# Zero multiplies on TensorE at the borders of stages, and own PSUM banks for keys and values, in a four-layer kernel on eight cores

## The chip, the cores and the metric

The program runs on the eight NeuronCores of one Trainium2 chip, which form two dies of four cores. Each core has the engines TensorE (PE), VectorE (DVE), ScalarE (ACT), GpSimd (POOL) and SyncE (SP), which here only issues DMAs, and each runs its own instruction stream; semaphores order them. The time is the device time of the slowest core in microseconds (us), and lower is better. TensorE's clock has two levels, 1.2 and 2.4 GHz; the profile gives the granted clock as a share of the higher one (0.5 or 1.0, and a value between for a stretch that holds both).

## The reference, cut to what matters

The input `x` is 2 batches of 1024 rows of 256 numbers. Four layers are each added to it:

```python
x = x + L0(x)   # attention, 16 heads of 64, one shared key/value head, cosine q and k, relative position bias
x = x + L1(x)   # mixture of 8 experts, 2 of them per row, and a shared expert
x = x + L2(x)   # attention without cosine; its bias is an input of 16 x 1024 x 1024
x = x + L3(x)   # as L0
# inside an attention layer
xn = ln(x, g);  q = xn @ Wq;  k, v = split(xn @ Wkv)
k, v = [null key; k], [null value; v]                  # one null key from the input cond_64
q, k = l2norm(q) * q_scale, l2norm(k) * k_scale        # L0 and L3 only
sim = q @ k.T * scale + [null_bias, bias];  causal and key masks
x_out = ln(softmax(sim) @ v reshaped to 1024 columns @ Wout, g_out)
```

All inputs are fp32. The products are taken in fp32 or as pairs of fp16 halves (a high and a low one), so that precision is kept.

## The kernel before, in words

Four cores share a batch. In layers L0 to L2 each core computes all 1024 rows of its batch (8 row tiles of 128); in L3 only its own two tiles. The program is a chain of stages, and each ends with a barrier of all engines (`Scope.close`), so nothing of the next stage begins before the slowest engine of this one is through. The stages are: tables (bias tables of L0 and L3); for an attention layer the projection (L0p, L2p, L3p), the attention itself (L0a, L2a, L3a) and the merge (L0m, L2m, L3m: transposes of the attention's output, product with Wout, layer norm, sum); and L1, the experts.

**The projection** (`project`, for L0p and L2p). PE transposes the normed rows (L949), ACT copies them out of PSUM (L851), and PE multiplies them with Wkv (L939) into `q_ps`, the banks that later hold the queries. ACT takes keys (L855) and values (L856) out of them, and only then may the queries' products begin: PE waits for `kv_taken`. The keys are split into halves (L738, L863, L864, L741), transposed by PE into `tr_ps` (L973, `turn_keys`) and placed by ACT (L869) and DVE (L747) in K1 and K2, which signals `emptied`.

In L0p (cosine) the query tiles come one after another: product (L963), norms on DVE and ACT, halves on ACT (L897) and DVE (L790), and fp16 transposes by PE (L992, `turn_q`), which wait for the low halves (`q_lo`). The null key's score of a tile is made by DVE (L802, L804).

In L2p (no cosine) the queries come in 8 pairs of heads of 1024 rows (`pair_products`, L1007): pair j uses `q_ps` if j is even and `tr_ps` if it is odd, and waits until pair j-2 has been read. ACT makes the high half of a pair (L911), DVE the low one (L810). SP, in its own program order, sends each pair off by DMA: pair 0 into the attention's first buffer (6 DMAs, L676 and L678), pairs 1 to 7 to DRAM (4 DMAs each, L674), and behind each pair one DMA that fetches a row of the bias (L236). Pair 0 goes into the buffer (`L_first_q` in the trace) that holds the halves of the keys until they have been transposed, so ahead of it SP waits for the two `emptied` signals of the placed keys:

```python
for j in range(PAIRS):
    if j == 0:
        for bank in range(2):
            sp.wait_ge(emptied[bank], 1)
    for ready, at_row, half in ((pair_split, 0, pair_hi), (pair_lo_ready, DH, pair_lo)):
        sp.wait_ge(ready, j + 1)
```

At the end of L2p, PE multiplies the 16 null-key columns for all tiles (L1034, 32 matmuls) and DVE makes the null scores NS of them (L832).

L3p (`project_own`) does the same for the two own tiles; there keys and values already have their own banks.

The functions that the change touches follow.

## Time and profile before

| what | us |
|---|---|
| median of 3 runs (all three: 994.8, 930.82, 906.05) | 930.82 |
| the profiled execution | 903.16 |
| its span (slowest core, core 2) | 901.4 |
| spans of the other cores | 889.9 to 899.1 |

| start of a stage's first matmul on core 2 | us |
|---|---|
| L0p, L0a, L0m | 65.78, 135.68, 329.80 |
| L1, L2p, L2a | 373.43, 481.66, 526.88 |
| L2m, L3p, L3a, L3m | 728.23, 774.50, 807.52, 883.38 |

PE is busy for 87% of the span, DVE for 81%, ACT for 65%. These shares are means over stages with different limits, so the stages are read one by one. The mean granted clock of core 2 is 0.942, and that of the other cores 0.938 to 0.946. The row of the page that gives the granted clock in 40 slices is at 9 or below where stages change and inside projections, and at full speed in most of the attention. Times in the trace are counted from the span's start.

### The profile page before, as it was taken

Reading aid. Unit: us, or ns where it says so; the run is one execution under the profiler, and the core shown is the slowest. Engines: PE = TensorE matmul, PEld = TensorE weight load, DVE = VectorE, ACT = ScalarE, POOL = GpSimd, SP = SyncE. Lnnn points to the kernel's source line nnn. Section 1 sums busy time; section 2 is a strip of 40 time slices with the busy share of each in tenths; the row PEclk is TensorE's granted clock in tenths of the full one; section 3 lists DMA queues with packets and bytes.
Section 4 is the critical chain, followed back from the end, with each engine's and each line's share of the span. In section 5 each row is a group of like instructions: output and inputs, shape, how many; then the busy total and the mean of one; then the engine's idle time right before and its main releaser. Section 6 shows DMA issues by size and latency. Waiting matters only on the chain. (4 is left out here: it accounts for less than half of the span.)

```text
span 901.4 us, 21793 instructions; the slowest of 8 cores (889.9 to 901.4 us)
## 1 busy us (share of the span) xinstructions
PE 783.8 (87%) x8084; PEld 606.2 (67%) x8084; DVE 729.0 (81%) x1594; ACT 586.2 (65%) x1276; POOL 251.6 (28%) x443
## 2 busy tenths in 40 slices
PE   5768859999999979689996988999999988657995
PEld 2325436788888869468885467788888878435775
DVE  7855878999999968576695468899999969576994
ACT  2345768999999956121103368999999942357992
POOL 0900001234443323280000003144443326001650
PEclk9889978999999999799998989999999999769997
DMA  5011234465432200200003749777677320116530
GB/s 131 0 25 31 70 94 119 113 141 124 132 84 84 43 1 1 59 0 1 1 1 105 204 115 261 231 235 226 230 240 230 115 57 2 47 48 169 167 109 12
DMA packets 75817, 91.43 MB, mean 101 GB/s; under 512 B 31620, under 2 KB 53024, under 8 KB 75712
## 3 DMA queue, kind: packets, MB, share of 16 engines
q1 hardware_dynamic: 74672, 89.00, 34.9%
q8 instruction: 64, 1.05, 0.5%
q10 hardware_dynamic: 1040, 1.05, 0.4%
q14 instruction: 41, 0.34, 0.1%
HBM read 79.89 MB, written 9.35 MB: 99 GB/s over the span
## 5 line engine op out<-in xcount | busy, mean ns | idle before, releaser
L1567 DVE CUSTOM_DVE_ANT_0 L2a_prob<-L2a_s_ps,L_bias,NS 128x512 f32<-128x512 f32 (+7 forms) x128 | 101.6, 811 | 8.7 <-PE L2a_s_ps L1506 6.9
L1567 DVE CUSTOM_DVE_ANT_0 L0a_prob<-L0a_s_ps,L_bias,NS 128x512 f32<-128x512 f32 (+7 forms) x128 | 101.4, 811 | 4.2 <-PE L0a_s_ps L1506 4.2
L1605 ACT ACTIVATE L2a_prob<-L2a_prob,L2a_ext 128x512 f32<-128x512 f32 (+7 forms) x128 | 98.6, 772 | 6.3 <-DVE L2a_ext L1567 6.1
L1518 PE MATMUL L0a_t_ps<-ident,L0a_prob 128*128 128x128 f32 x576 | 101.1, 281 | 0.5 <-ACT L0a_prob L1605 0.5
L1605 ACT ACTIVATE L0a_prob<-L0a_prob,L0a_ext 128x512 f32<-128x512 f32 (+7 forms) x128 | 98.7, 772 | 4.1 <-DVE L0a_ext L1567 3.9
L1518 PE MATMUL L2a_t_ps<-ident,L2a_prob 128*128 128x128 f32 x576 | 100.4, 280 | 0.5 <-ACT L2a_prob L1605 0.5
L1576 DVE SCALAR_TENSOR_TENSOR L2a_pT_lo<-L2a_t_ps,L2a_pT_hi 128x512 f16<-128x512 f32 x144 | 94.7, 685 | 3.1 <-ACT L2a_pT_hi L1614 2.9
L1576 DVE SCALAR_TENSOR_TENSOR L0a_pT_lo<-L0a_t_ps,L0a_pT_hi 128x512 f16<-128x512 f32 x144 | 94.8, 685 | 2.9 <-ACT L0a_pT_hi L1614 2.7
L1614 ACT ACTIVATE L2a_pT_hi<-L2a_t_ps 128x512 f16<-128x512 f32 x144 | 83.4, 590 | 5.2 <-PE L2a_t_ps L1518 4.0
L1614 ACT ACTIVATE L0a_pT_hi<-L0a_t_ps 128x512 f16<-128x512 f32 x144 | 81.9, 587 | 2.3 <-PE L0a_t_ps L1518 1.4
L1518 PEld LDWEIGHTS L0a_t_ps<-ident,L0a_prob 128*128 128x128 f32 x576 | 65.6, 142 | 5.9 <-ACT L0a_prob L1605 1.0
L1534 PE MATMUL L2a_o_ps<-V,L2a_pT_hi 128*128 128x64 f16 x576 | 65.8, 193 | 4.1 <-issue 2.6
L1534 PE MATMUL L0a_o_ps<-V,L0a_pT_hi 128*128 128x64 f16 x576 | 65.7, 193 | 2.2 <-ACT L0a_o_sb L1624 0.7
L1518 PEld LDWEIGHTS L2a_t_ps<-ident,L2a_prob 128*128 128x128 f32 x576 | 64.8, 141 | 1.6 <-ACT L2a_prob L1605 1.2
L1536 PE MATMUL L2a_o_ps<-V,L2a_pT_lo 128*128 128x64 f16 x576 | 65.7, 193 | 0.0
L1535 PE MATMUL L2a_o_ps<-V,L2a_pT_hi 128*128 128x64 f16 x576 | 65.7, 193 | 0.0
L1536 PE MATMUL L0a_o_ps<-V,L0a_pT_lo 128*128 128x64 f16 x576 | 65.6, 193 | 0.0
L1535 PE MATMUL L0a_o_ps<-V,L0a_pT_hi 128*128 128x64 f16 x576 | 65.6, 193 | 0.0
L1502 PE MATMUL L2a_s_ps<-K,L_first_q 128*128 128x512 f16 x192 | 62.7, 331 | 3.2 <-PEq L105 1.6
L1502 PE MATMUL L0a_s_ps<-K,L_first_q 128*128 128x512 f16 x192 | 62.2, 333 | 3.0 <-PEq L105 2.2
L1506 PE MATMUL L2a_s_ps<-K,L_first_q 128*128 128x512 f16 x192 | 62.5, 330 | 0.0
L1506 PE MATMUL L0a_s_ps<-K,L_first_q 128*128 128x512 f16 x192 | 61.2, 332 | 0.0
(487 smaller groups left out, 2390.3 us busy)
## 6 DMA issues: line engine op xcount, KB each, us to landing
L_bias<-table SPq DMA_DIRECT2D x32, 512.0 KB, 4.8
L_bias<-in_fside_16xSxS SPq DMA_DIRECT2D x16, 512.0 KB, 7.1
L_first_q<-qT SPq DMA_DIRECT2D x28, 256.0 KB, 3.9
L_bias<-in_fside_16xSxS SPq DMA_DIRECT2D x16, 448.0 KB, 6.0
L_bias<-in_fside_16xSxS SPq DMA_DIRECT2D x16, 384.0 KB, 7.3
qT<-O SPq DMA_DIRECT2D x10, 512.0 KB, 3.8
L_bias<-in_fside_16xSxS SPq DMA_DIRECT2D x16, 320.0 KB, 4.8
L_bias<-in_fside_16xSxS SPq DMA_DIRECT2D x16, 256.0 KB, 4.1
```

Of the source, the lines that this page charges most:

```text
L1502: pe.matmul(out[:, c:c + w], q1[b][:, r * P:(r + 1) * P], K1[:, keys + c:keys + c + w], start=True, stop=False)
L1506: last = pe.matmul(out[:, c:c + w], q2[b][:, r * P:(r + 1) * P], K2[:, keys + c:keys + c + w], start=False, stop=True)
L1518: last = pe.transpose(t_ps[bank][:, j * P:(j + 1) * P], prob[u % 2][:, i * P:(i + 1) * P], ident[:, :])
L1534: pe.matmul(sums, hi, v_hi, start=c == 0, stop=False)
L1535: pe.matmul(sums, hi, v_lo, start=False, stop=False)
L1536: last = pe.matmul(sums, lo, v_hi, start=False, stop=c == key_tiles[r] - 1)
L1567: v.tensor_tensor_reduce(out=prob[par][:, at:at + n], in0=score_tile(p), in1=src, scale=unscale, scalar=NS[:, u, r:r + 1], op0=ALU.add, op ...
L1576: v.scalar_tensor_tensor(out=pT_lo[slot][:, :], in0=t_ps[bank][:, :], scalar=P_SCALE, in1=pT_hi[slot][:, :], op0=ALU.mult, op1=ALU.subtrac ...
L1605: a.activation(prob[par][:, at:at + n], prob[par][:, at:at + n], ACT.Exp, bias=ext[par][:, r:r + 1], scale=-1.0, accum_out=rsum[u % 3][:, ...
L1614: a.activation(pT_hi[slot][:, :], t_ps[bank][:, :], ACT.Copy, scale=P_SCALE).then_inc(hi_ready, 1)
```

## The change

First, a matmul of 128x128 fp16 zeros with 128x512 zeros (`keep_warm`), whose result nobody reads, is issued n times at the places of the list. The zeros are made by POOL at the very start.

- L0p and L2p: 6 at the start; L0p also 16 and 12 ahead of the last two `turn_q`, before their wait for `q_lo`, and 8 at the end
- L0a, L2a, L3a: 7 at the end
- L0m: 10 ahead of each of the last two transposes for the experts; L2m: 4 ahead of each of the last two `pick_own`
- L1: 5 at the end
- L3p: 5 at the start, 9 ahead of the first `turn_q`, 7 at the end

Second, in L0p and L2p keys and values get two PSUM banks of their own (`kv_ps`), which also take the transposes of the keys. PE no longer waits for `kv_taken` ahead of the first query product. ACT takes keys and values in 4 pieces (L0p) or 6 (L2p) instead of 2.

Third, in L2p Wkv is widened by the null key's 16 columns (144 instead of 128), so that the 32 matmuls at the end go, and DVE makes NS right after the keys' product, in three instructions, ahead of ACT's first piece. `turn_keys` goes from behind pair 0 to behind pair 2, and the placing of the keys from ahead of pair 0's halves to behind those of pair 2; the steps of the values move later by two pairs. In L0p the null scores move from DVE to POOL.

```diff
+def keep_warm(pe, zeros, out, n):
+    for _ in range(n):
+        pe.matmul(out, zeros[:, 0:P], zeros[:, :], start=True, stop=True)
...
+    wide = 2 * DH + (0 if cosine else H)
+    kv_banks = [kv_ps[:, 0, :], kv_ps[:, 1, :]] + ([] if cosine else [tr_ps[:, 0, :]])
...
+            if not cosine:
+                v.wait_ge(kv_product, 1)
+                for part in kv_parts:
...
+                last.then_inc(null_done, 1)
             keys()
             largest_value()
-            place_keys()
...
             a.wait_ge(kv_product, 1)
-            kv = q_ps[:, :].rearrange("p (t n) -> p t n", t=NT)
-            a.activation(k_raw[:, :, :], kv[:, :, 0:DH], ACT.Copy)
-            a.activation(v_raw[:, :, :], kv[:, :, DH:2 * DH], ACT.Copy).then_inc(kv_taken, 1)
+            if not cosine:
+                a.wait_ge(null_done, 1)
+            for raw, at_col in ((k_raw, 0), (v_raw, DH)):
+                for part in kv_parts:
+                    first, n, _ = part
+                    last = a.activation(raw[:, first:first + n, :], kv_of(part, at_col, at_col + DH), ACT.Copy)
+            last.then_inc(kv_taken, 1)
...
             def turn_q(t):
+                keep_warm(pe, keep["zeros16"], kv_ps[:, 0, :], {NQ - 2: 16, NQ - 1: 12}.get(t, 0))
                 pe.wait_ge(q_lo, t + 1)
...
                 pair_products(0)
-                turn_keys()
+                pe.wait_ge(kv_taken, 1)
                 for j in range(1, PAIRS):
                     pair_products(j)
-                    if j == 1:
+                    if j == 2:
+                        turn_keys()
+                    if j == 3:
                         turn_value()
-                    if j == 3:
+                    if j == 5:
                         spread_value()
-                for t in range(NT):
-                    for k in range(KD):
-                        last = pe.matmul(x_ps[:, 1, t * H:(t + 1) * H], ...
-                last.then_inc(null_product, 1)
```

PE in L2p, from the keys' products to the stage's end. `L2p_q_ps` and `L2p_tr_ps` are the two places of the pairs, four rows of 512 columns for each of two contraction halves; the transposes of `L_first_q` are `turn_keys`, those of `L2p_vmx` the step of the largest value. Before:

```order
L939 MATMUL L2p_q_ps<-Wkv,L2p_xT 128x128 x6
L1007 MATMUL L2p_q_ps<-L2p_xT,Wq 128x512 x4
L973 MATMUL L2p_tr_ps<-ident,L_first_q 128x128 x16
L1007 MATMUL L2p_tr_ps<-L2p_xT,Wq 128x512 x4
L979 MATMUL L2p_x_ps<-ident,L2p_vmx 1x128
L1007 MATMUL L2p_q_ps<-L2p_xT,Wq 128x512 x4
```

The same place now:

```order
L978 MATMUL L2p_kv_ps<-Wkv_null,L2p_xT 128x144 x2
L978 MATMUL L2p_tr_ps<-Wkv_null,L2p_xT 128x144 x4
L1041 MATMUL L2p_q_ps<-L2p_xT,Wq 128x512 x4
L1041 MATMUL L2p_tr_ps<-L2p_xT,Wq 128x512 x4
L1041 MATMUL L2p_q_ps<-L2p_xT,Wq 128x512 x4
L1012 MATMUL L2p_kv_ps<-ident,L_first_q 128x128 x16
L1041 MATMUL L2p_tr_ps<-L2p_xT,Wq 128x512 x4
L1018 MATMUL L2p_x_ps<-ident,L2p_vmx 1x128
```

The transposes of the keys stood between pair 0 and pair 1 and now stand between pair 2 and pair 3.

ACT in L2p, from the last copies of transposed rows on; `O` holds the halves of the pairs, `K` the placed keys. Before:

```order
L855 ACTIVATE L2p_k_raw<-L2p_q_ps 128x512
L856 ACTIVATE L2p_v_raw<-L2p_q_ps 128x512
L863 ACTIVATE L_first_q<-L2p_k_raw 128x8x64
L864 ACTIVATE L_first_q<-L2p_k_raw 128x8x64
L869 ACTIVATE K<-L2p_tr_ps 128x1024
L911 ACTIVATE O<-L2p_q_ps 128x1024
L911 ACTIVATE O<-L2p_tr_ps 128x1024
```

Now:

```order
L891 ACTIVATE L2p_k_raw<-L2p_kv_ps 128x192 x2
L891 ACTIVATE L2p_k_raw<-L2p_tr_ps 128x128
L891 ACTIVATE L2p_v_raw<-L2p_kv_ps 128x192 x2
L891 ACTIVATE L2p_v_raw<-L2p_tr_ps 128x128
L899 ACTIVATE L_first_q<-L2p_k_raw 128x8x64
L900 ACTIVATE L_first_q<-L2p_k_raw 128x8x64
L947 ACTIVATE O<-L2p_q_ps 128x1024
L947 ACTIVATE O<-L2p_tr_ps 128x1024
L947 ACTIVATE O<-L2p_q_ps 128x1024
L905 ACTIVATE K<-L2p_kv_ps 128x1024
```

The copy that signals `emptied` for the first bank stood ahead of the high half of pair 0 and now stands behind that of pair 2; DVE's copy of the second bank moves likewise behind its third low half. SP's program is the same as before, its wait for both signals still ahead of pair 0.

PE at the end of L0p now; before, the rows named zeros were not there and the three groups of 16 transposes stood in a row. `L0p_xT_k` holds the halves of a query tile.

```order
L1032 MATMUL L0p_tr_ps<-ident,L0p_xT_k 128x128 x16
L113 MATMUL L0p_kv_ps<-zeros 128x512 x16
L1032 MATMUL L0p_tr_ps<-ident,L0p_xT_k 128x128 x16
L113 MATMUL L0p_kv_ps<-zeros 128x512 x12
L1032 MATMUL L0p_tr_ps<-ident,L0p_xT_k 128x128 x16
L113 MATMUL L0p_kv_ps<-zeros 128x512 x8
```

The zeros stand in PE's order ahead of the transposes that wait for the low halves, and the last eight ahead of the barrier.

## Rows read from the trace of the kernel before

**Rows 1.** Windows, core 2: busy us per engine (instructions), granted clock, DMA.
```profile
core 2: us, PE busy (x) PEld busy (x) DVE busy (x) ACT busy (x) POOL busy (x), PEclk, DMA share, GB/s
124.20:141.30 17.10, 8.84 (x50) 5.95 (x51) 9.75 (x17) 9.30 (x17) 0.00 (x0) 0.51 0.35 92
329.00:332.40 3.40, 2.60 (x13) 2.63 (x14) 0.06 (x1) 0.56 (x1) 0.00 (x0) 0.54 0.00 0
332.40:335.80 3.40, 2.35 (x18) 2.11 (x18) 2.45 (x2) 2.01 (x3) 1.02 (x1) 0.96 0.02 5
796.60:810.30 13.70, 7.91 (x47) 5.09 (x47) 9.78 (x26) 6.66 (x13) 1.80 (x1) 0.51 0.31 78
882.00:892.20 10.20, 8.09 (x37) 7.71 (x37) 2.97 (x5) 3.33 (x3) 0.00 (x0) 0.51 0.00 0
```

**Rows 2.** Timeline of PE, L1 start: start, duration, line, operation [idle before].
```profile
375.29 0.63 PE L1953 MATMUL L_pg<-expert_xT_lo,expert_w_hi 128*128 128x512 f32 x1
...
379.55 0.63 PE L1954 MATMUL L_pu<-expert_xT_hi,expert_w_lo 128*128 128x512 f32 x1
```

**Rows 3.** Timeline of PE, L0a: the first matmuls at the higher clock.
```profile
142.59 0.38 PE L1506 MATMUL L0a_s_ps<-K,L_first_q 128*128 128x512 f16 x1
142.81 0.38 PE L1502 MATMUL L0a_s_ps<-K,L_first_q 128*128 128x512 f16 x1
```

**Rows 4.** Timeline of PE, L0p start.
```profile
68.61 0.64 PE L949 MATMUL L0p_x_ps<-ident,L0p_xn 128*128 128x128 f32 x2
...
69.87 0.38 PE L949 MATMUL L0p_x_ps<-ident,L0p_xn 128*128 128x128 f32 x2
...
70.53 0.38 PE L949 MATMUL L0p_x_ps<-ident,L0p_xn 128*128 128x128 f32 x2
```

**Rows 5.** Timeline of PE, L0p end: the last two turns.
```profile
126.10 1.89 PE L992 MATMUL L0p_tr_ps<-ident,L0p_xT_k 128*128 128x128 f16 x16 [4.68 <-DVE L0p_xT_k L790]
131.58 1.89 PE L992 MATMUL L0p_tr_ps<-ident,L0p_xT_k 128*128 128x128 f16 x16 [3.59 <-DVE L0p_xT_k L790]
```

**Rows 6.** Waits of DVE, 135 to 142 us: total, times, longest.
```profile
DVE L0a_prob L1567 <- PE L0a_s_ps L1506: 4.2, 3, 2.7
```

**Rows 7.** Timeline of PE, L0m start.
```profile
329.80 3.32 PE L1753 MATMUL L0m_t_ps<-ident,O 128*128 128x128 f32 x16 [2.98 <-PEq L105]
```

**Rows 8.** Timeline, L2p: PE, and the last DVE row of the largest value.
```profile
490.85 3.67 PE L1007 MATMUL L2p_q_ps<-L2p_xT,Wq 128*128 128x512 f32 x8 [1.27 <-ACT L2p_v_raw L856]
...
494.36 1.06 PE L973 MATMUL L2p_tr_ps<-ident,L_first_q 128*128 128x128 f16 x16
...
494.95 0.16 DVE L754 TENSOR_TENSOR L2p_vmx<-L2p_vmx 128x1 f32<-128x1 f32 x1
...
496.29 3.67 PE L1007 MATMUL L2p_tr_ps<-L2p_xT,Wq 128*128 128x512 f32 x8 [0.87 <-DVE K L747]
...
521.01 4.30 PE L1034 MATMUL L2p_x_ps<-w_null,L2p_xT 128*128 128x16 f32 x32
```

**Rows 9.** Timeline of SP, L2p: its first DMA, the eighth, and the last.
```profile
497.04 0.50 SPq L676 DMA_DIRECT2D L_first_q<-O  x1
...
501.41 2.39 SPq L674 DMA_DIRECT2D qT<-O  x4
...
524.68 0.58 SPq L236 DMA_DIRECT2D L_bias<-in_fside_16xSxS  x1
```

**Rows 10.** Groups by line, ACT and DVE in L2p: the halves of pairs.
```profile
L911 ACT ACTIVATE O<-L2p_tr_ps 128x1024 f16<-128x1024 f32 x4 | 4.1, 1024 | 10.3 <-PE L2p_tr_ps L1007 10.3
L810 DVE SCALAR_TENSOR_TENSOR O<-L2p_tr_ps,O 128x1024 f16<-128x1024 f32 x4 | 4.9, 1225 | 9.5 <-ACT O L911 9.5
```

**Rows 11.** Timeline of PE, L3p: first query product, first turn, largest value.
```profile
776.63 5.18 PE L1319 MATMUL L3p_q_ps<-Wq,L3p_xT 128*128 128x512 f32 x8
...
796.96 1.86 PE L1328 MATMUL L3p_tr_ps<-ident,L3p_xT_k 128*128 128x128 f16 x16
800.42 0.37 PE L1352 MATMUL L3p_x_ps<-ident,L3p_vmx 128*1 128x128 f32 x1 [1.60 <-DVE L3p_vmx L1190]
```

More of the change, by code:

```diff
@@ L615, in project, with kv_of @@
     tr16 = tr_ps[:, :, :].bitcast(F16)
+    kv_ps = ps("kv_ps", [P, 2, ONE_BANK])
+    kv16 = kv_ps[:, :, :].bitcast(F16)
+    wide = 2 * DH + (0 if cosine else H)
+    kv_banks = [kv_ps[:, 0, :], kv_ps[:, 1, :]] + ([] if cosine else [tr_ps[:, 0, :]])
+    per_bank = ONE_BANK // wide
+    kv_parts = [(first, min(per_bank, NT - first), kv_banks[first // per_bank]) for first in range(0, NT, per_bank)]
+    def kv_of(part, a, b):
+        first, n, bank = part
+        return bank[:, 0:n * wide].rearrange("p (t n) -> p t n", n=wide)[:, :, a:b]
     ones_made = sem("ones_made")
@@ L693, in _ @@
             pool.memset(q2[DH:P, :, :], MASK).then_inc(ones_made, 1)
+            if cosine:
+                pool.wait_ge(ones_made, 1)
+                pool.wait_ge(nks_ready, 1)
+                for t in range(NQ):
+                    wait(pool, null_done, t)
+                    pool.wait_ge(q_taken, t + 1)
+                    pool.wait_ge(rn_ready, t + 1)
+                    pool.tensor_tensor(ns[:, :], null_raw[:, t % 2, :], rn[:, t % 2, :], ALU.mult).then_inc(null_sum, 1)
+                    pool.wait_ge(null_sum, 2 * t + 1)
+                    pool.tensor_scalar(ns[:, :], ns[:, :], nks[:, 3:4], None, ALU.mult).then_inc(null_sum, 1)
+                    pool.wait_ge(null_sum, 2 * t + 2)
+                    pool.tensor_tensor(NS[:, :, t], ns[:, :], nb[:, :], ALU.add).then_inc(null_done, 1)
         @block.vector
@@ L746, in place_keys @@
                 v.wait_ge(turned[1], 1)
-                v.tensor_copy(K2[:, :], tr16[:, 1, :]).then_inc(emptied[1], 1)
+                v.tensor_copy(K2[:, :], kv16[:, 1, :]).then_inc(emptied[1], 1)
             def largest_value():
@@ L868, in place_keys @@
                 a.wait_ge(turned[0], 1)
-                a.activation(K1[:, :], tr16[:, 0, :], ACT.Copy).then_inc(emptied[0], 1)
+                a.activation(K1[:, :], kv16[:, 0, :], ACT.Copy).then_inc(emptied[0], 1)
             def take_q(t):
@@ L937, in keys_and_values_of @@
                 place = key_place(t)
+                out = kv_banks[place // per_bank][:, at(place % per_bank, wide)]
                 for k in range(KD):
-                    last = pe.matmul(q_ps[:, at(place, P)], xT_k[:, k, at(place, P)], Wk[:, k, :], start=k == 0, stop=k == KD - 1)
+                    last = pe.matmul(out, xT_k[:, k, at(place, P)], keep["w"]["Wkv_null"][:, k, 0:wide],
+                                     start=k == 0, stop=k == KD - 1)
                 if t == NT - 1:
                     last.then_inc(kv_product, 1)
+            keep_warm(pe, keep["zeros16"], tr_ps[:, 1, :], 6)
             KV_LAG = 2
@@ L972, in turn_keys @@
                     for n in range(NT):
-                        last = pe.transpose(tr16[:, half, at(n, P)], k_halves[:, half, n, :], ident16[:, :])
+                        last = pe.transpose(kv16[:, half, at(n, P)], k_halves[:, half, n, :], ident16[:, :])
                     last.then_inc(turned[half], 1)
@@ L995, in pair_products @@
             def pair_products(j):
-                if j == 0:
-                    pe.wait_ge(kv_taken, 1)
-                else:
-                    for bank in range(2):
-                        pe.wait_ge(emptied[bank], 1)
                 wait(pe, pair_lo_ready, j - 1)
@@ L1732, in pick_own @@
                     pe.wait_ge(keep["own_in"], 16)
+                if t >= tiles - 2:
+                    keep_warm(pe, keep["zeros16"], t_ps[:, 0, 0:ONE_BANK], 4)
                 wait(pe, added, t + 1)
@@ L1740, in turn_x @@
             def turn_x(t):
+                if t >= tiles - 2:
+                    keep_warm(pe, keep["zeros16"], t_ps[:, 0, 0:ONE_BANK], 10)
                 wait(pe, added, t + 1)
```

63 lines of the change are left out of this document (35 added, 28 removed).

## The prediction

> **What bounds the kernel now.** I read the spans and clocks of the cores first: all eight are alike, core 2 is the slowest, and at a mean granted clock of 0.942 it lacks 0.058 of 901.4 us at full speed, which at half clock means some 104 us spent at 1.2 GHz. Then the table of starts: the program is a chain of eleven stages with a barrier behind each, so a change at the borders is worth what the first wait of the next stage loses, and no more. Then the windows around the borders [rows 1], for where the low clock stands: from 124.2 us, where PE waits in L0p, into L0a; at the start of L0m; from the end of L3p into L3a; from the end of L3a into L3m. PE is busy for about half of the first and third and for most of the last. Last the timelines of L2p, where the change reorders work: PE takes pair 1 from 496.29 us on, the others behind it, and last 4.30 us of null columns [rows 8], while SP sends its DMAs from 497.04 to 525.26 us, so both end within a microsecond of each other [rows 9].
>
> The sum is made against the profiled execution, 903.16 us, with 1.8 us around its span. That execution is 0.3% below the fastest of the runs shown and 27.7 us below their median.
>
> **The price of the zeros.** The nearest row is the attention's fp16 matmul of the same shape: 0.22 us from start to start at the higher clock [rows 3], and 0.43 us at the lower (ten steps from 375.29 to 379.55 us) [rows 2]. So 16 zeros take 3.5 or 6.8 us, 12 take 2.6 or 5.1, nine 1.9 or 3.9, eight 1.7 or 3.4.
>
> **L0p.** At the start a tile's step is 1.26 us at the lower clock and 0.66 at the higher [rows 4]. PE is idle before, which covers the six zeros; two steps can become short, so the gain lies between 0 and 1.2 us, and I take 0.9, since nothing but the clock distinguishes the steps. At the end PE waits 4.68 and 3.59 us for the low halves [rows 5]; 16 and 12 zeros fit at the higher clock. The last turn may gain 0.4 (half of what 16 transposes in 1.89 us could), the eight zeros behind it cost some 0.3, as 2.2 us lie between its end and L0a's first matmul: together -0.1, between -0.9 and +1.7. The null scores that leave DVE I take at nothing, since DVE waits for ACT's high half in every tile; without that cover they would be a gain of some tenths. The four pieces for k and v stand ahead of a chain on ACT that also holds back the first query tile, so the earlier product is worth nothing.
>
> **L0a, L0m, L1.** At the start of L0a DVE waits 4.2 us in three waits for scores, of which 2.7 is the first, the border itself [rows 6]. At the higher clock at most the other 1.5 go: -1.4, at worst 0. L0m begins with 16 transposes in 3.32 us [rows 7]; half of that time could go, but the first product needs the first eight and then two other engines, so -0.9. In L1 twelve matmuls at 0.43 could run at 0.22, -2.5; but between the last zeros and them lie the router's small steps, so I take half, -1.2.
>
> **L2p, where I expect a loss.** Before, the keys' product ended at 489.6 us (490.85 less the wait of 1.27), and PE's wait for k and v went with it [rows 8]. Now: up to three shorter steps at the start, 0.6 each by L0p's rows [rows 4], of which I take -1.6; 32 matmuls an eighth wider, 0.11 us each (0.66 for six), +0.4. So E, the product's end, is 488.4. From here:
>
> - k and v: before E+1.3; now three NS instructions and six pieces in a row, +1.1 (between +0.5 and +2): E+2.4.
> - the keys' chain and the largest value on DVE took 4.3 us from there (490.85 to 495.11) [rows 8]: E+6.7. Only then comes the low half of pair 0, 1.2 us [rows 10]: E+7.9. Pair 2 waits for it; pairs take 3.5, so PE would have been there at E+7.0.
> - pair 2 ends at E+11.4, the keys' transposes at E+12.5. ACT's high half of pair 2 ends at E+12.4, DVE's low half at E+13.6, and the copy of K2, 0.9 as before (from the transposes' end to pair 1), at E+14.5.
>
> Only this copy lets SP go, since its wait for `emptied` stands ahead of pair 0: 503.0 instead of 497.04 us. Behind it 42 DMAs are queued (7, then 7 times 5). When SP was not waiting, seven took 4.37 us, 0.62 each [rows 9]; 42 take 26.2, to 529.2 us. Before it ended at 525.26. PE, freed of the 4.30 us of null columns, is through with the pairs at about E+29.7, 518 us, and waits for nothing but the barrier: **the work that goes from PE was hidden by SP, and SP starts 6 us later.** +4.0, between +2.5 and +5.5. L2a begins at the low clock as before, since PE is idle even longer: 0.
>
> **L2m, L3p, L3a, L3m.** L2m begins as L0m, -0.9. In L3p the first eight products take 5.18 us where the same shape took 3.67 [rows 8, 11]: -1.5, between -0.3 and -2. The nine zeros stand on PE directly ahead of the first turn at 796.96; behind it PE waited 1.60 us [rows 11], which covers most of 1.9, and the turns get shorter: +0.2, between -0.8 and, at the lower clock, +2.2. L3a as L0a, -1.2. In L3m PE is busy for 8.09 of 10.2 us at the low clock [rows 1]; half of that, 4 us, is the bound; the first matmuls and the steps of DVE and ACT between leave -2.0.
>
> **Sum:** -0.9 -0.1 -1.4 -0.9 -1.2 +4.0 -0.9 -1.5 +0.2 -1.2 -2.0 = -5.9, so 897.3 us, predicted as 897, 0.7% faster. Two per cent, 18 us, is what a measurement of this kernel can tell from no change.
>
> **A rule against half of the gains.** In L0m PE did nothing but 16 fp32 transposes from 329.80 us on, and the granted clock went from 0.54 in the first 3.4 us to 0.96 in the next [rows 1, 7]. The Trainium skill ("TensorE: Matmul & The Clock Gate", Part 4) says that transposes do not count as PE being busy in the way that raises the clock; by it the zeros at stage starts that are followed by transposes would have to raise the clock alone. This trace disagrees for fp32 transposes, so the sum keeps these gains; the rule remains a rival.
>
> **The rivals.**
>
> 1. SP keeps up. If the keys' placing came earlier than I reckon, SP could start with the low half of pair 0 at E+7.9, 496.3 us, and its 26.2 us would end at 522.5, -2.7 instead of +4.0: 890.6 us. For it: PE, ACT and DVE end by 521. Against: ACT and DVE have the copies behind pair 2's halves in their own order, and SP has its wait ahead of pair 0, whose buffer holds the keys' halves until then. 0.1.
> 2. The clock terms come at their good ends (L1 -2.5, L3m -4, L3p -2 and -0.8, the others as bounded): some 6 us more, 891, and with the first rival 885. 0.12.
> 3. Transposes do not raise the clock: the gains at the starts of L0p, L2p, L0m, L2m and L3m, 6.3 us, are lost: 903.6. 0.08.
> 4. The other side: zeros do not raise the clock, or not before their burst is over, and run at 0.43 us themselves. Then 11.6 us of gains are lost, and the zeros stick out of their waits: 16 by 2.1, twelve by 1.5, eight by 1.7, nine by 2.1 more than counted. -5.9 +11.6 +7.4 = +13.1: 916 us, slower. It decides as soon as more than half of the clock terms fail. For it: the clock already fell at 124.2 us although 16 transposes stood between the two waits; against: in L1 and L0a matmuls of exactly this shape brought the clock back [rows 2, 3]. 0.08.
> 5. Every low stretch costs half its length. The rows speak against: the four main windows hold 44.4 us [rows 1], and my terms that lie in them come to 5.4, since PE waits there or others do. The Trainium skill (same page, "HAM oscillation") reckons a throttled time's cost as half of it; by that all 104 us would be worth 52, and the time with L2p's loss 855. 0.02.
>
> The forecast itself has 0.6. Its own range, from the bounds of the large terms (the clock's -5 to +6, L2p's +-1.5), is 891 to 904. The range that holds 8 in 10 takes in the first three rivals at the lower side and half of the fourth at the upper; there it also takes in that the runs shown lie up to their median 27.7 us above the profiled one: 886 to 923. Faster by over 2% (below 885): half of rival 2 and rival 5, 0.09. Slower by over 2%: the upper end of rival 4, 0.04. Within: 0.87.
>
> **What would show it.** The granted clock at 1.0 at the starts of L0m, L2m, L3m and L1, and still 0.5 at that of L2a; a step of 0.66 us from the first tiles of L0p and L2p on; the last turns of L0p no later than their low halves; PE's pairs ending 2 to 3 us earlier, with SP's first DMA near 503 us and its last at 529, and L2p's barrier waiting for SP; L3p unchanged in length between 794 and 804. The forecast is wrong if SP's DMAs do not follow one another at 0.62 us, or if the zeros are seen at 0.43 us ahead of the turns.

## The result: 2.05% slower, by spells of a lower clock

The changed kernel took 925.89 us (median of four runs, 918.77 to 928.71); the kernel before, beside it, 919.31 (906.05 to 994.8). The ratio is 1.0205, with an interval of 1.0166 to 1.0243. This ratio, like those further down, leaves out a run over 1.5% above the fastest of its kernel or with one die over 1% longer than the other at a lower clock; so it sets 906.05 and 907.8 of the kernel before against all four runs of the changed kernel. The interval reaches from below 2% to above it. The forecast was 897 us, with 886 to 923 as its range, so the time lies above the range and the sign is wrong.

First come the spans and clocks of the cores. This is the list of cores of the changed kernel: span and mean granted clock.

```profile
core 0: 926.9 us, clock 0.907
core 2: 903.0 us, clock 0.942
core 4: 924.7 us, clock 0.910
core 6: 890.3 us, clock 0.968
core 7: 893.9 us, clock 0.966
```

Before, all eight cores were alike. Now they fall into pairs: cores 6 and 7 are shorter than seven of before's eight and have the higher clock that the zeros were to bring (0.966 against 0.942); cores 0 and 1, and 4 and 5, are 30 us longer at a clock below that of before; 2 and 3 lie between. The same program ran on all of them, and of the 36 us between core 0 and core 6, 29 lie in L0p, L0a, L2p and L2a. The clock over the whole span of core 0, a digit for each fortieth of it, shows what is different there (from the page of the profile, tenths of full speed):

```profile
PEclk9987888888999999899998878888999999879999
```

There are two stretches of seven and eight tenths, from L0p into L0a and from L2p into L2a, where PE has dense matmuls. The windows give the number. First core 0 (busy us of PE, PEld, DVE, ACT and POOL with the instructions, granted clock, DMA share, GB/s), then core 6:

```profile
80.60:232.40 151.80, 146.50 (x1417) 104.69 (x1416) 123.46 (x244) 122.53 (x256) 40.75 (x71) 0.81 0.41 98
240.00:330.00 90.00, 89.58 (x1312) 73.42 (x1311) 90.00 (x203) 88.08 (x211) 33.74 (x60) 1.00 0.30 70
541.40:659.30 117.90, 117.02 (x1470) 96.13 (x1471) 101.77 (x222) 102.59 (x230) 34.13 (x60) 0.81 0.69 199
```
```profile
80.60:232.40 151.80, 139.59 (x1618) 102.19 (x1617) 133.58 (x271) 132.47 (x289) 44.16 (x79) 0.99 0.42 112
541.40:659.30 117.90, 116.67 (x1750) 97.62 (x1749) 115.08 (x258) 114.28 (x267) 45.02 (x76) 1.00 0.80 245
```

In the first 151.80 us the trace has 1417 matmuls of core 0 and 1618 of core 6. Core 0's granted clock is 0.81 in both parts of that window (80.6 to 135 us and 135 to 232 us), so it is no mean of full and half speed; and at 240 us, amid the same stage, it is back at 1.00. So the clock has a third level here, 0.81 of 2.4 GHz, beside the two that the prediction reckoned with. I call such a stretch a spell. In this profile and the others that show one, a long spell lies on two neighbouring cores together (0 and 1, 2 and 3, 4 and 5, or 6 and 7); here cores 2 and 3 have theirs from 776 us on, in L3p and L3a. In L0a the matmuls themselves are longer in it (groups by line, 150 to 225 us, core 0 and then core 6; mean ns behind the busy time):

```profile
L1539 PE MATMUL L0a_s_ps<-K,L_first_q 128*128 128x512 f16 x34 | 14.8, 436 | 0.0
```
```profile
L1539 PE MATMUL L0a_s_ps<-K,L_first_q 128*128 128x512 f16 x39 | 14.8, 381 | 0.0
```

In stages, L0a of core 0 takes 203.2 us instead of core 6's 193.4, and L2a 212.7 instead of 197.6; L0p, most of it in the first spell, is 2.7 us longer, and L2p, in the second, 1.5. One spell costs some 12 to 17 us here, and core 0 has two.

The Trainium skill ("TensorE: Matmul & The Clock Gate", Part 1, the peak-current limiter) states a level of 13/16, 0.81, for a whole die once three of its cores run dense matmuls, held while the load lasts. The level agrees with the rows; the extent in this profile does not: in the window 80.60 to 232.40 us core 2 has 0.98 beside core 0's 0.81 on the same die, and on core 0 the clock came back while L0a went on. The measurement decides. Runs in which a whole die is slow exist too: in seven of 115 later runs of the kernel before (975 to 993 us) all four cores of one die have a mean clock of 0.78 to 0.85. No trace of such a run was kept.

**Without spells.** Cores 6 and 7 had none, so their stages can be held against before's (from the first matmul of a stage that is not a zero to that of the next, L3m to the end of the span; before: median of eight cores). Measured is the mean of cores 6 and 7 less before, beside the prediction's term:

| stage | before | after, cores 6 / 7 | measured | predicted |
|---|---|---|---|---|
| L0p | 69.9 | 69.6 / 69.7 | -0.3 | -1.0 |
| L0a | 194.1 | 193.4 / 192.6 | -1.1 | -1.4 |
| L0m | 43.6 | 42.9 / 42.9 | -0.7 | -0.9 |
| L1 | 107.3 | 106.3 / 107.0 | -0.7 | -1.2 |
| L2p | 45.3 | 48.1 / 47.7 | +2.7 | +4.0 |
| L2a | 198.2 | 197.6 / 198.1 | -0.3 | 0 |
| L2m | 45.6 | 43.0 / 43.5 | -2.3 | -0.9 |
| L3p | 32.3 | 33.7 / 33.8 | +1.4 | -1.3 |
| L3a | 79.1 (73.8 to 84.3) | 79.2 / 79.6 | not to be seen | -1.2 |
| L3m | 16.4 | 15.1 / 15.1 | -1.4 | -2.0 |

The sum is -2.7 us without L3a, against -5.9 predicted with it. From L0p's first matmul to the end, cores 6 and 7 take 828.9 and 829.9 us and before's cores 832.8 (median), 3.4 less. (Core 6's own span is 8 us below that of core 6 before, but 4 of these lie ahead of L0p, whose start varies between 61 and 67 us from core to core in both profiles.)

### The profile page after: what moved, and what is told of

It reads as the page before. It is cut to its first block and busy times, and to the rows that moved or that the text cites. A ratio compares the mean times of both kernels' runs of the same rounds, so it can differ in the third digit from the quotient of the medians.

```text
span 926.9 us, 21997 instructions; the slowest of 8 cores (890.3 to 926.9 us)
## 1 busy us (share of the span) xinstructions
PE 837.4 (90%) x8175; PEld 632.0 (68%) x8175; DVE 725.4 (78%) x1579; ACT 594.4 (64%) x1282; POOL 266.3 (29%) x468
## 5 line engine op out<-in xcount | busy, mean ns | idle before, releaser
L1555 PE MATMUL L2a_t_ps<-ident,L2a_prob 128*128 128x128 f32 x576 | 107.9, 296 | 0.0
L1555 PE MATMUL L0a_t_ps<-ident,L0a_prob 128*128 128x128 f32 x576 | 106.7, 294 | 0.0
L1653 ACT ACTIVATE L2a_pT_hi<-L2a_t_ps 128x512 f16<-128x512 f32 x144 | 84.5, 592 | 11.9 <-PE L2a_t_ps L1555 10.7
L1653 ACT ACTIVATE L0a_pT_hi<-L0a_t_ps 128x512 f16<-128x512 f32 x144 | 83.5, 591 | 7.0 <-PE L0a_t_ps L1555 4.9
L1539 PE MATMUL L2a_s_ps<-K,L_first_q 128*128 128x512 f16 x192 | 67.1, 353 | 8.7 <-PEq L105 8.2
L1555 PEld LDWEIGHTS L0a_t_ps<-ident,L0a_prob 128*128 128x128 f32 x576 | 68.8, 148 | 5.9 <-issue 0.8
L1571 PE MATMUL L2a_o_ps<-V,L2a_pT_hi 128*128 128x64 f16 x576 | 69.1, 198 | 1.3 <-ACT L2a_o_sb L1663 0.6
L1571 PE MATMUL L0a_o_ps<-V,L0a_pT_hi 128*128 128x64 f16 x576 | 68.6, 197 | 1.8 <-ACT L0a_o_sb L1663 0.7
L1555 PEld LDWEIGHTS L2a_t_ps<-ident,L2a_prob 128*128 128x128 f32 x576 | 69.5, 149 | 0.7
L1572 PE MATMUL L2a_o_ps<-V,L2a_pT_hi 128*128 128x64 f16 x576 | 68.6, 197 | 0.0
L1573 PE MATMUL L2a_o_ps<-V,L2a_pT_lo 128*128 128x64 f16 x576 | 68.6, 197 | 0.0
L1572 PE MATMUL L0a_o_ps<-V,L0a_pT_hi 128*128 128x64 f16 x576 | 68.1, 196 | 0.0
L1573 PE MATMUL L0a_o_ps<-V,L0a_pT_lo 128*128 128x64 f16 x576 | 68.1, 196 | 0.0
L1543 PE MATMUL L2a_s_ps<-K,L_first_q 128*128 128x512 f16 x192 | 67.2, 354 | 0.0
L1539 PE MATMUL L0a_s_ps<-K,L_first_q 128*128 128x512 f16 x192 | 64.8, 347 | 1.8 <-PEq L105 0.9
L1543 PE MATMUL L0a_s_ps<-K,L_first_q 128*128 128x512 f16 x192 | 64.0, 347 | 0.0
```

What stands on the lines that cost most here:

```text
L1539: pe.matmul(out[:, c:c + w], q1[b][:, r * P:(r + 1) * P], K1[:, keys + c:keys + c + w], start=True, stop=False)
L1543: last = pe.matmul(out[:, c:c + w], q2[b][:, r * P:(r + 1) * P], K2[:, keys + c:keys + c + w], start=False, stop=True)
L1555: last = pe.transpose(t_ps[bank][:, j * P:(j + 1) * P], prob[u % 2][:, i * P:(i + 1) * P], ident[:, :])
L1571: pe.matmul(sums, hi, v_hi, start=c == 0, stop=False)
L1572: pe.matmul(sums, hi, v_lo, start=False, stop=False)
L1573: last = pe.matmul(sums, lo, v_hi, start=False, stop=c == key_tiles[r] - 1)
```

## The experiments

Two theories stood at the start. One: the changed instructions make the kernel slower by themselves (L2p, L3p, the zeros in the way). The other: the stages behave much as predicted, and the time is set by how many pairs of cores fall into a spell. The first runs take the change apart, the later ones repeat it on three further chips, since the chips differ. A number that helps: in each run the mean clock of a core tells its spells, since each takes some 0.033 from it (before 0.94, 0.91, 0.88; change 0.966, 0.935, 0.91 for none, one, two). "Pairs" below are the pairs of cores with a spell, of all pairs in all runs, counted by this mean; "ratio" is to the kernel before on the same chip.

| kernel | chip | ratio | interval | median us (runs) | pairs |
|---|---|---|---|---|---|
| e1_no_zeros | 4 | 1.0063 | 1.0043 to 1.0082 | 912.17 (9) | 0 of 36 |
| e2_zeros_alone | 4 | 0.9869 | 0.9814 to 0.9924 | 895.43 (4) | 2 of 16 |
| e3_no_start_zeros | 4 | 0.9967 | 0.9945 to 0.9989 | 903.87 (10) | 2 of 40 |
| e4_start_zeros_only | 4 | 1.0038 | 1.0016 to 1.0060 | 909.07 (10) | 0 of 40 |
| before | 4 | | | 906.36 (24) | 2 of 96 |
| e5_change_again | 9 | 1.0011 | 0.9931 to 1.0091 | 913.55 (12) | 20 of 48 |
| e6_keys_early | 9 | 0.9922 | 0.9833 to 1.0011 | 907.38 (13) | 23 of 52 |
| e7_keys_early_no_nine | 9 | 0.9933 | 0.9882 to 0.9984 | 906.29 (14) | 22 of 56 |
| e8_zeros_no_nine | 9 | 0.9906 | 0.9839 to 0.9973 | 920.22 (14) | 22 of 56 |
| e9_keep_first_wait | 9 | 0.9826 | 0.9737 to 0.9915 | 897.35 (6) | 4 of 24 |
| e10_change_third | 9 | 1.0026 | 0.9976 to 1.0077 | 912.52 (12) | 22 of 48 |
| e11_no_zeros_in_L0p | 9 | 0.9993 | 0.9938 to 1.0047 | 912.95 (14) | 14 of 56 |
| e12_no_zeros_again | 9 | 1.0085 | 1.0028 to 1.0141 | 920.26 (12) | 17 of 48 |
| before, two sets | 9 | | | 909.69 (35), 913.48 (28) | 65 of 252 |
| e13_change_first_wait | 11 | 0.9936 | 0.9894 to 0.9977 | 904.95 (14) | 13 of 56 |
| e14_best_no_L0p_zeros | 11 | 0.9897 | 0.9854 to 0.9940 | 902.01 (12) | 14 of 48 |
| e15_best_again | 11 | 0.9885 | 0.9821 to 0.9950 | 898.69 (6) | 8 of 24 |
| e16_change_fourth | 11 | 0.9997 | 0.9944 to 1.0049 | 912.90 (14) | 24 of 56 |
| before | 11 | | | 912.95 (29) | 34 of 116 |
| e17_first_wait_again | 12 | 0.9948 | 0.9889 to 1.0006 | 898.38 (12) | 6 of 48 |
| e18_change_fifth | 12 | 1.0021 | 0.9978 to 1.0064 | 909.55 (12) | 11 of 48 |
| before | 12 | | | 912.01 (23) | 20 of 92 |

### The zeros and the rest, apart (e1, e2, e3, e4)

e1 has the change without a single zero; e2 is the kernel before with the zeros alone, in a bank of their own; e3 drops the zeros at the starts of L0p, L2p and L3p; e4 keeps these alone.

```diff
@@ e1, keep_warm
-    for _ in range(n):
+    for _ in range(0):
@@ e2, the kernel before, project (and the same zeros as the change elsewhere)
+    z_ps = ps("z_ps", [P, ONE_BANK])
...
+            keep_warm(pe, keep["zeros16"], z_ps[:, :], 6)
@@ e3, project and project_own
-            keep_warm(pe, keep["zeros16"], tr_ps[:, 1, :], 6)
-            keep_warm(pe, keep["zeros16"], kv_ps[:, 0:ONE_BANK], 5)
@@ e4, all others, as
-                keep_warm(pe, keep["zeros16"], kv_ps[:, 0, :], 8)
```

> The changed kernel with every zero multiply left out; own banks, wide products and the later placing of keys stay. In the changed kernel's trace the granted clock stood at 0.81 for 152 us from L0p on and again for 118 us in L2a, on four of the eight cores, while cores 6 and 7 never had it and ended at 890 to 894 us. Theory A (the zeros bring this: they lift the clock, so the cores enter the dense fp32 products at full speed): no core at a mean clock under 0.93 here, 0.81 nowhere in the trace, and the time is that of before plus L2p's loss of about 4 us and less some tenths, 905 to 909. Theory B (the reordered products bring it): two or more cores at about 0.91 and 918 to 929 us, as with the zeros. Theory C (it comes to any kernel by chance): some runs with it, some without, here as in the kernel before.

> The kernel before with all zero multiplies of the change at the same places (into a PSUM bank of their own in L0p and L2p), and nothing else of the change. Theory A: 0.81 in the trace, cores at about 0.91, 918 to 930 us. Theory B: none of it; the clock gains alone without L2p's loss, so the forecast's -9.9 against the profiled 903: 893 us. Theory C: mixed runs.

> The changed kernel without the zeros at the starts of the three projections (6, 6 and 5); all others stay. If it is the full clock at the start of the projections that lets the dense products draw too much (A, narrow), 0.81 goes and the time is about 900. If any zeros do it (A, wide), or the reordering (B), it stays, 918 to 929.

> The changed kernel with the zeros at the starts of the three projections alone. A, narrow: 0.81 as with all zeros, 918 to 930. A, wide, with the cause in the other zeros: none, about 903. B: 0.81 here too.

On this chip long spells are rare in any kernel, so the four can be compared as work. They are not free of 0.81, though: in all four profiles cores 0 to 3 have stretches of 2 to 11 us of it in L2p or just ahead of it, and in e2 that stage takes 46.2 us on cores 0 and 1, which end last, and 43.1 to 44.1 on cores 4 to 7. No profile shows whether the kernel before has them on this chip. The reordering alone costs 0.6% (e1), the zeros alone gain 1.3% (e2, four runs), some 12 us. Held against e1, the zeros that do not stand at starts gain 1.0% (e3) and those at the starts 0.25% (e4, whose interval touches that of e1). Nothing here is near 2% slower. The change itself did not run on this chip; its repeats follow.

### The change again (e5, e10, e16, e18)

The kernel is the change itself, on other chips; there is no edit.

> The changed kernel itself, more often. Without the start zeros it ran at 903.9 us and showed 0.81 only in spells of 3 to 7 us; with all of them its first four runs stood at 919 to 929, with pairs of cores at a mean clock of 0.91. Theory C (the long 0.81 was the lot of those four runs): most runs here at 897 to 902, since the parts alone gave +0.6% and -1.3%, and few or none above 915. Theory D (start zeros and reordered products together bring it, neither alone): nearly all runs again at 918 to 930 with two or more cores under 0.93.

> The changed kernel beside the two others. Its cores that show no 0.81 end at 889 to 898 us, as before in both earlier profiles. Each spell of 0.81 on a pair of cores costs that pair 13 to 14 us, so a run without one shows 897 to 901, with one 909 to 915, with two 919 to 929. If the change brings the spells (D), it has more of them per run than the kernel before and than the one without zeros here; if they come from the chip alone (C), the same number.

> The changed kernel as control on the same chip: 897 to 901 us in a run without a spell, 909 to 917 with one per pair, spells on some 4 in 10 pairs, if the chip is like the last two.

> The changed kernel as its partner: a spell on over 4 in 10 pairs if the gap brings them, the same share as its partner if not.

In 50 runs the four ratios are 0.9997 to 1.0026: the same as before, not 2% slower. Sorted by the largest number of spells on a pair, the change took 900.65 us with none (5 runs), 912.3 with one (40); the kernel before 903.8 (36 runs) and 913.0 (56). So without spells the change is 0.3% faster, in line with the stages above. Pair by pair it is the same: where neither core had a spell, the longer of the two ended at 896 to 897 us in the change and at 899 to 900 us in the kernel before (medians of each set on the three chips). But 77 of the change's 200 pairs had a spell, against 119 of 460 of before beside it, and 45 of its 50 runs at least one, against 79 of 115. The excess is not on every chip: 42 of 96 against 65 of 252 on chip 9, 24 of 56 against 34 of 116 on chip 11, and 11 of 48 against 20 of 92 on chip 12, where over 4 in 10 were expected of e18 if the idle time described below brings them. The first four runs, by the same count, had 13 spells on 9 of 16 pairs; in three of them a pair had two, and these are the three between 924.8 and 928.7 us. A number like the first result's is rare: 5 of the 50 runs had a pair with two spells or more. The two runs of before that the first ratio counts, 906.05 and 907.8, lie among its runs without a spell here (899.9 to 907.8), so that ratio held runs with spells against runs without.

### L2p: the keys earlier (e6), and without the nine zeros (e7)

The prediction's mechanism for L2p is that SP stands ahead of pair 0 and waits for a copy behind pair 2's halves. e6 turns the keys a pair earlier and places them first; e7 does that and drops the nine zeros ahead of L3p's first turn.

```diff
@@ e6, DVE's and ACT's order of pairs (two places)
-                    if j == 2:
+                    if j == 0:
@@ e6, PE
-                    if j == 2:
+                    if j == 1:
@@ e7, e6 and project_own
-            keep_warm(pe, keep["zeros16"], x_ps[:, 0, :], 9)
```

> The changed kernel with the transposes of the keys behind pair 1 instead of pair 2 and their placing behind the halves of pair 0. If SP's start is what L2p's end hangs on, SP's first DMA comes 18.1 us after the stage's start instead of 23.0, its last ends at about 44.3 instead of 49.3, and L2a begins 5 us earlier; the time falls by 5 us against the changed kernel in the same state of the clock. If the pairs or the barrier set the end, nothing changes. On 0.81: D expects it here too, C not.

> As the one before, and without the nine zeros ahead of the first turn in L3p. The changed kernel's L3p is 35.2 us where the kernel before had 33.2 to 34.3, though its start is faster. If the nine zeros stand in the way of the first turn there, L3p gets 1.5 to 2 us shorter; if they pay by the clock behind them, L3a's start gets as much longer and the time stays.

SP's timeline in L2p (start, duration, line, operation), the first and the last DMA of the 42, of the change on core 6, then of e6 on core 0:

```profile
494.18 0.50 SPq L699 DMA_DIRECT2D L_first_q<-O  x1
...
519.89 0.58 SPq L243 DMA_DIRECT2D L_bias<-in_fside_16xSxS  x1
```
```profile
491.72 0.50 SPq L699 DMA_DIRECT2D L_first_q<-O  x1
...
517.42 0.59 SPq L243 DMA_DIRECT2D L_bias<-in_fside_16xSxS  x1
```

Both rows stand 25.7 us apart from first to last start: the queue takes 26.3 us, and only its start counts. From the stage's start (the small memset ahead of it) the first DMA is at 23.1 us in the change and at 17.5 in e6; L2a begins 5.6 us earlier. Pairs without a spell ended at 890.6 us (median) instead of 896 to 897. So L2p is explained, and the order of the keys is worth 6 us by itself. The nine zeros: L3p takes 33.3 us in e6 and 32.7 in e7 (medians of eight cores, which lie 1 to 2 us apart), so they cost some 0.7 us, less than the 1.5 to 2 expected. Spells were as frequent as in the change.

### Zeros alone, without the nine (e8)

```diff
@@ e2 without
-            keep_warm(pe, keep["zeros16"], x_ps[:, 0, :], 9)
```

> The kernel before with the zeros alone, without the nine in L3p. The zeros alone gave 895.4 us. By the same reasoning 893.5 to 894 if the nine cost more than they bring, 895 to 896 if not. On 0.81: D expects only short spells, C the same share of runs as in all others.

The two runs without a spell took 890.8 and 893.3 us, the first the fastest of what had run so far; but 22 of 56 pairs had spells, against 29 of 140 of the kernel before beside it, and the median of all is 920.22. So spells were as frequent as in the change without any of the reordering. On the nine zeros e8 says nothing: it ran on another chip than e2, and L3p takes 33.5 us in its profile and 33.2 in that of e2.

### The wait ahead of L0p's first query product (e9, e13, e15, e17)

The prediction held the earlier product for worth nothing. The timeline of PE in L0p says otherwise: the change on core 6, then e13 (the change with the wait put back) on core 0:

```profile
67.81 3.60 PE L1002 MATMUL L0p_q_ps<-Wq,L0p_xT 128*128 128x512 f32 x8
...
74.78 1.37 PE L1012 MATMUL L0p_kv_ps<-ident,L_first_q 128*128 128x128 f16 x16 [3.01 <-DVE L_first_q L774]
75.94 5.07 PE L1002 MATMUL L0p_q_ps<-Wq,L0p_xT 128*128 128x512 f32 x8
```
```profile
70.37 3.67 PE L1004 MATMUL L0p_q_ps<-Wq,L0p_xT 128*128 128x512 f32 x8 [1.39 <-ACT L0p_v_raw L891]
...
75.78 1.07 PE L1014 MATMUL L0p_kv_ps<-ident,L_first_q 128*128 128x128 f16 x16 [1.39 <-DVE L_first_q L774]
76.68 3.65 PE L1004 MATMUL L0p_q_ps<-Wq,L0p_xT 128*128 128x512 f32 x8
```

With the wait gone the product starts earlier, but the keys do not: two idle times of 1.39 us become one of 3.01, and behind it the granted clock stands at half. The window on core 6:

```profile
75.10:78.50 3.40, 3.40 (x17) 1.96 (x15) 2.88 (x6) 1.97 (x2) 1.35 (x1) 0.54 0.00 0
```

The second product then takes 5.07 us instead of 3.65 and ends 1.6 us later, counted from the stage's first transpose (61.40 and 62.32 us). A wait on PE that was taken away was replaced by one about as long as both in sum, and it cost the clock. e9 (with e7's edits) and e13 (the change alone) put it back; e15 is e9 again, e17 is e13 again.

```diff
@@ project, PE, ahead of the query products
+                if t == 0:
+                    pe.wait_ge(kv_taken, 1)
```

> As the keys placed early without the nine zeros, and in L0p PE waits for k and v again ahead of the first query product. In all kernels with the reorder PE then idles some 3 us ahead of the keys' transposes, the granted clock shows 0.5 for 3.4 us from there, and the second query tile comes 1.7 us later than in the kernel with zeros alone (22.7 against 20.8 us after the stage's start). If the early product is what opens this gap, the 0.5 goes, L0p is 71.5 us instead of 72.9, and the time falls by 1.5. If the smaller pieces for k and v or POOL's null scores are it, L0p stays at 72.9.

> The changed kernel with one line of before put back: in L0p PE waits for k and v ahead of the first query product. On cores without a spell of 0.81 L0p falls from 72.9 to 71.3 us and the time by 1.5. On spells: so far a pair of cores had one in 42 of 96 cases in the changed kernel, in 65 of 252 in the kernel before, and in 4 of 24 with this wait and the keys placed early. If the gap and the half clock of 3.4 us ahead of the second query product bring the spells, they fall here to the number of before or under it; if they come with the zeros in L0p, they stay at some 4 in 10.

> The kernel with the first wait kept, the keys placed early and without the nine zeros, once more, since it had only six runs: 890 to 892 us where no pair has a spell, 902 to 905 with one; faster than before by 1.2% or more in both kinds of run taken alone.

> The changed kernel with the wait for k and v kept in L0p, once more: 898 us without a spell, 903 to 906 with one. In the last call 13 of its 56 pairs had a spell and 24 of 56 in the changed kernel beside it. If the gap ahead of the second query product is what makes spells more frequent, the same again: a share under 3 in 10 here, over 4 in 10 in the changed kernel. If that was chance, equal shares.

Put back in the change, the wait gives ratios of 0.9936 and 0.9948 on two chips where the change itself has 0.9997 and 1.0021. Pairs without a spell end at 894.0 and 893.8 us, instead of 896.7: some 3 us, of which L0p gives 1.6 (68.0 us without a spell, instead of 69.6). The rest is spells: 13 of 56 pairs against 24 on one chip, 6 of 48 against 11 on the other. Of what was expected of the second comparison, under 3 in 10 with the wait and over 4 in 10 without, the first half came and the second did not. With all three edits the kernel is at 0.9826 and 0.9885 of the one before: **897 and 899 us, 1.2 to 1.7% faster than the kernel before, in six runs each.**

Does the drop to half clock lead to the spell? In e16's profile, core 4, the two stand in a row (windows as above):

```profile
75.90:79.30 3.40, 3.40 (x12) 1.78 (x10) 2.76 (x5) 2.09 (x3) 1.66 (x1) 0.53 0.00 0
79.30:92.20 12.90, 11.83 (x52) 6.40 (x50) 9.69 (x18) 7.72 (x13) 3.58 (x7) 0.99 0.10 27
92.20:250.90 158.70, 153.81 (x1642) 114.63 (x1642) 132.60 (x268) 134.11 (x287) 46.34 (x80) 0.81 0.39 106
250.90:320.00 69.10, 68.81 (x1010) 56.37 (x1008) 69.10 (x156) 67.42 (x163) 26.26 (x45) 1.00 0.24 78
```

Half clock at 76, full at 79, a spell from 92 on, full clock again at 251. In the eight profiles of kernels with the idle time of 3 us on these three chips, spells begin so on 12 of 32 pairs, between 84 and 99 us, behind the drop; in the five profiles with the wait (e9, e13, e14, e15, e17) one of 20 begins there. That speaks for it. Against it: the latter have seven other pairs whose spells begin at 19 to 20 us, in the tables stage, so that in all 8 of their 20 pairs have a spell and 14 of the other 32; the first result's began at 70 us, ahead of the drop (core 0: 0.81 from 70.9 us, half clock from 77.4); its core 6 had the drop and no spell; and e8 had spells without the idle time.

### The zeros of L0p (e11, e14) and no zeros, again (e12)

e11 is the change without L0p's zeros, e14 is e9 without them, e12 is e1 on a chip where spells are frequent.

```diff
@@ e11, e14: project
-            keep_warm(pe, keep["zeros16"], tr_ps[:, 1, :], 6)
+            keep_warm(pe, keep["zeros16"], tr_ps[:, 1, :], 0 if cosine else 6)
...
-                keep_warm(pe, keep["zeros16"], kv_ps[:, 0, :], {NQ - 2: 16, NQ - 1: 12}.get(t, 0))
...
-                keep_warm(pe, keep["zeros16"], kv_ps[:, 0, :], 8)
```

> The changed kernel without its zeros in L0p, all others kept. The spells seen so far begin in the middle of L0p. If the zeros there bring them (the clock is up earlier and the dense products of all cores then fall together), they fall here to the number of the kernel before; if not, they stay as in the changed kernel. Where no core has 0.81, the time is that of the changed kernel plus 1 to 2 us.

> The changed kernel without any zeros, once more beside the changed kernel. The structure alone was 0.6% slower than before, 912 us. If spells need the zeros, none or as few as in the kernel before; if the structure brings them, as many as in the changed kernel.

> The kernel with the first wait kept, the keys placed early and no nine zeros in L3p, and now no zeros in L0p. If the zeros in L0p bring spells, fewer pairs here have one than beside it in the same kernel with them; where no core has one, the time is 1 to 2.5 us longer, as the starts of L0p and L0a are at half clock again.

Without these zeros the change has spells on 14 of 56 pairs, as often as the kernel before (36 of 112 beside it), with the idle time of 3 us still there; without any zeros on 17 of 48. In e14, where the wait is back, dropping them changes little: 14 of 48 pairs against 8 of 24 in e15. The ratio of e11 is no better than the change's, since what it saves in spells it loses in work (901.8 us in its runs without one). So the kernels with the idle time and without the zeros of L0p (e11, e12) had about as many spells as the kernel before, and kernels with the zeros and without the idle time had more in e8 but not in e9, e13, e15 and e17; neither can be called the cause.

**What stays open.** What sets off a spell, and why on one pair and not another. Shown is that it is what the first result is made of: the stages of the cores without one came out within some 3 us of their predicted sum, and runs without one are no slower than before's. That putting one wait back makes it rarer by its nature, and that the changed kernel has more spells by its nature, is not shown: the first rests on two comparisons, the second on 77 of 200 pairs against 119 of 460, with no difference on one of three chips, and all of it on runs that are not independent of one another.

## Why the prediction was wrong, step by step

- **The step that failed: the base of the sum.** "The sum is made against the profiled execution, 903.16 us", which had no spell, and neither the sum nor a rival has a term for a clock that falls below full speed inside the attention. "At half clock means some 104 us" is a right reading of that one profile, but not of the kernel's other runs, of which two of the three shown stood at 930.82 and 994.8 us (no trace of these two was kept). The range took in their median's distance of 27.7 us with no mechanism for it. Later runs showed a mechanism: a run of before with one spell on a pair lies at 913, with two at 933 us (medians of 56 and 15 runs). A rival "a pair at 0.81 for the length of a spell, 12 to 17 us each" would have given some 912 and 927 us, the second above the range.
- **The price of the zeros**: right at either clock. Zeros start 0.22 or 0.43 us apart, and L0p's first six run at half clock, while the steps behind them are 0.66 us.
- **L0p**: the step "the earlier product is worth nothing" missed. It costs 1.6 us, through the idle time and the half clock above, and left -0.3 of what is -1.9 with the wait back (L0p 68.0 us, e15, core 0).
- **L0p's end**: right. PE, core 6, the turns [rows 5] and L0a's first matmul:

```profile
116.96 3.62 PE L113 MATMUL L0p_kv_ps<-zeros 128*128 128x512 f16 x16
121.81 1.07 PE L1032 MATMUL L0p_tr_ps<-ident,L0p_xT_k 128*128 128x128 f16 x16 [1.23 <-DVE L0p_xT_k L824]
122.71 2.75 PE L113 MATMUL L0p_kv_ps<-zeros 128*128 128x512 f16 x12
127.29 1.07 PE L1032 MATMUL L0p_tr_ps<-ident,L0p_xT_k 128*128 128x128 f16 x16 [1.83 <-DVE L0p_xT_k L824]
128.20 1.89 PE L113 MATMUL L0p_kv_ps<-zeros 128*128 128x512 f16 x8
131.01 0.38 PE L1539 MATMUL L0a_s_ps<-K,L_first_q 128*128 128x512 f16 x1 [0.93 <-PEq L105]
```

  The zeros fit into the waits, which still end on DVE, and the turns take 1.07 us instead of 1.89.
- **L0a, L0m, L1**: right in sign and near in size, -2.5 of -3.5. L0m's turns run at a granted clock of 1.00 from the first on (321.4 to 331.6 us, core 6). In L1 seven of the first matmuls, from the third on, run at half clock again; the router's steps lie between them and the last zeros, and half of -2.5 was still too much.
- **L2p**: the mechanism was right, the term a little large. SP's first DMA came at the product's end +14.1 us (predicted +14.5), its 42 DMAs took 26.3 us (26.2), and the barrier waits for it. It is +2.7 instead of +4.0 by small parts: the product's end lay 1.5 us earlier in the stage instead of 1.2, SP's start came 0.4 sooner behind it, and L2a began 1.3 us behind SP's last DMA where before it was 1.6 (core 2). The work taken from PE was indeed hidden. L2a begins at half clock, as foretold.
- **L2m**: -2.3 of -0.9. The windows show the start at full clock (718.0 to 724.4 us, 1.00), and the zeros between its last tiles were not in the sum; how much each gave was not parted.
- **L3p**: the larger term missed. The timeline of core 6 [rows 11]:

```profile
760.44 1.33 PE L113 MATMUL L3p_kv_ps<-zeros 128*128 128x512 f16 x5 [1.99 <-PEq L105]
762.33 2.34 PE L1333 MATMUL L3p_x_ps<-ident,L3p_xn 128*128 128x128 f32 x8 [0.56 <-DVE L3p_xn L1160]
764.47 5.50 PE L1352 MATMUL L3p_q_ps<-Wq,L3p_xT 128*128 128x512 f32 x8
...
785.07 3.76 PE L113 MATMUL L3p_x_ps<-zeros 128*128 128x512 f16 x9
788.62 1.13 PE L1361 MATMUL L3p_tr_ps<-ident,L3p_xT_k 128*128 128x128 f16 x16
```

  The five zeros run at full clock, and yet the granted clock is 0.52 from 761.2 to 768.0 us, so the products behind take 5.50 us where -1.5 was booked. But shorter products bring little here: on cores 1 and 4 of the same profile, which have no spell in this stage, they take 3.60 us, 1.9 less, and L3p is 33.3 and 33.4 us, 0.3 to 0.4 less. On core 6 PE waits 3.27 us for DVE's halves of the keys behind the second such product. Before's eight cores had 4.1 to 5.3 us there, and the sum took the second longest. The nine zeros, behind that wait, run at half clock and stand 3.76 us ahead of the turns; what that costs at the stage's end is the 0.7 us between e6 and e7, inside the bounds of -0.8 to +2.2 that were named. The rest of the +1.4 was not traced.
- **L3m**: right in kind, -1.4 of -2.0. The 16 turns at its start, core 2 before and core 6 now:

```profile
883.38 3.65 PE L1753 MATMUL L3m_t_ps<-ident,O 128*128 128x128 f32 x16 [2.82 <-PEq L105]
```
```profile
875.21 1.94 PE L1796 MATMUL L3m_t_ps<-ident,O 128*128 128x128 f32 x16 [1.31 <-PEq L105]
```

  **L3a**: before, its length varies by 10 us from core to core, so -1.2 can be neither seen nor excluded.
- **The rule on transposes**: in L0m, L2m and L3m the stage begins with transposes behind zeros, and the clock is 1.00, so rival 3 did not come. The Trainium skill ("TensorE: Matmul & The Clock Gate", Part 4) would leave this to the zeros alone; in the changed kernel the two stand together and cannot be parted, so the row that speaks is before's, without zeros [rows 1, 7].
- **The rivals**: rival 4, the other side, came at single places (the nine zeros of L3p at 0.43 us) and not as a whole. Rival 5 is out: e2 has all zeros and gains 12 us, not half of 104. Rival 1's price came with e6's order, in which L2p takes 42.6 us, 2.7 less than before. The stages' sum of -2.7 us lies within 891 to 904, the forecast's own range, but it owes that in part to luck: L2p and L2m came out 2.7 us better than their terms and L3p 2.7 us worse.

## What to carry to other kernels

Before pricing a change of a few us on eight cores, look at what sets the spread of the runs shown: where a spell costs 12 us or more on a pair of cores, the chance of one is the largest term, and it belongs among the rivals, with the spans and clocks by core as its sign. Filling waits with zeros pays at the ends of stages, where the wait is longer than the zeros, and can cost where they stand ahead of work that is due (0.7 us in L3p). A wait taken from an engine is worth something only if what it waits for next comes earlier too; otherwise short idle times add up to a long one, and here the clock fell behind it.

## What was not expected of the hardware

- A granted clock of 0.81 on neighbouring pairs of cores, in stretches such as 92.20 to 250.90 us (158.7 us), which mostly begin in a projection or the tables stage and end inside an attention while the load goes on. In the first result's profile those of cores 0 and 1 and of cores 4 and 5, on different dies, begin within 2 us of one another, counted from each core's start. They came on 26% of before's pairs on three chips and on 2 of 96 on a fourth.
- One idle time of 3.01 us of PE was followed by 3.4 us at half clock, two of 1.39 us with work between them were not.
- L3p's window has half clock although zeros had run directly ahead of it (from core 6):

```profile
761.20:768.00 6.80, 6.10 (x16) 2.92 (x14) 2.98 (x10) 2.04 (x6) 0.00 (x0) 0.52 0.47 154
```

  On core 6 six zeros at L2p's start were followed by steps of full clock and five at L3p's were not; on cores 1 to 4 those five were too.
